# Layer 3 experts in 40 groups of 128 rows in place of 24 groups of 256, and one vector copy moved ahead in layer 1 attention

## The chip, the cores and the metric

The kernel runs on one core of one Trainium2 chip. Such a core has five engines with a queue of instructions each: TensorE (PE in the profile: matrix products into the accumulator memory PSUM; its weight loads are shown apart as PEld), VectorE (DVE), ScalarE (ACT), GpSimd (POOL) and SyncE (SP, which here only issues DMAs). Sixteen DMA engines move data between HBM and the on-chip memory. The engines wait for each other by semaphores, which the kernel's author wrote by hand. The metric is the device time in microseconds, a median over several runs.

## The reference, cut to what matters

The program is a tower of four layers over 8 sequences of 512 tokens (4096 rows) of width 192. Each layer is an attention part and a feed-forward part. Two places matter here.

Layer 1 attention replaces softmax by random features: q and k (12 heads of 16) are projected on 64 features, exponentiated, and the output is `phi(q) (phi(k)^T v) / (phi(q) sum phi(k))`, then an output projection, a residual and a layer norm.

The expert part that closes layer 3's "attn" half sends each token to one of 8 experts:

```python
gates = jax.nn.softmax(xt @ Wg + bg, axis=-1)
top1 = jnp.argmax(gates, axis=-1)
for e in range(E):                                   # E = 8
    h = jax.nn.gelu(xt @ W1[e] + b1[e], approximate=False)   # 192 -> 768
    y = h @ W2[e] + b2[e]                                    # 768 -> 192
    out = jnp.where((top1 == e)[:, None], y, out)
```

## The kernel before, in words

The stages follow each other with a barrier between them: embedding, layer 0 attention (names `l0a_`), layer 1 attention (`l1a_`), layer 1 experts (`l1f_`), layer 2 attention and experts (`l2a_`, `l2f_`), layer 3 router (`l3a_`), layer 3 experts (`l3m_`), the last router (`l4r_`) and the last experts (`l4m_`). In each stage every engine has its own straight list of instructions, written out by loops over batches or groups; that written order is the order of execution.

**Layer 1 attention** (`stage_l1_attention`, from L2090). A batch is one sequence of 512 tokens, `TB` = 4 tiles of 128. On VectorE, before iteration b's own work stands, at the end of iteration b - 1, the first layer norm of batch b + 2: `first_statistics` (L2474 to L2479, which ends in `l1a_veps`), then `first_norm` (L2489 and L2492), whose scale `l1a_rstd` GpSimd computes from `l1a_veps` at L2199. Iteration b opens with `copy_aT(b - 1)` (L2540), which copies the transposed attention result `l1a_ps_t` out of PSUM to `l1a_aT`, and `add_attended(b - 1)` (L2547). TensorE transposes in `turn_back` (L2344), then runs `query_features` (L2334) and then `project_out` (L2355), which needs `l1a_aT`, and after it `project` (L2284 to L2288) for the next batch and `key_values` (L2367), with products of 34 columns.

**Layer 3 router** (`token_router_stage`, from L3345). Each token gets a slot in a sorted list `d_l_xs` whose groups of `TG` times 128 rows belong to one expert each. There are `NG` = 32 / TG + 8 groups, enough for any split; all of them are computed, whether full or not. At the end five long VectorE operations (L3748, L3749, L3752 to L3754) and a short one (L3751) on one partition, with NG x 8 x 8 elements, give the expert of every group, which is stored to HBM and read by the next stage.

**Layer 3 experts** (`expert_stage`, from L3048, called at L4033 with the name `l3m`). Per group g:

- SyncE loads the rows x (three buffers), reads the expert's number from memory (L3105), and loads the first weight `w1` in three DMAs (L3110 to L3112, 768 KB, two buffers) and the second `w2` (L3116, 576 KB, three buffers) with the biases. In the queue's order L3116 of group g waits until the second product of group g - 3 is done; the biases follow, then x of group g + 2, then `w1` of group g + 1.
- GpSimd rounds `w1` to the short float format in which TensorE takes one pass (`w1h`, L3178), then forms the rest (`w1l`, L3180); VectorE does a small part of it (L3297).
- TensorE makes the first product with five rounded passes for each of 6 column blocks (L3215 to L3219; the moving operand has as many columns as the group has rows), transposes the rows of the next group (L3198, L3200), and makes the second product of the group before (L3229: per 128 rows 6 products with 192 columns, each of which stands as two records in the trace, since full precision takes two passes).
- ScalarE applies gelu (L3261), VectorE adds the bias (L3319), ScalarE stores.

So for one group TensorE's work in L3215 to L3219 grows with the group's rows only in the width of a product; the number of products, the weight transfers, the rounding and the DMA issues are per group, whatever its size.

Of the kernel before, what the change touches and what calls it, by code (L numbers as in the profile page):

```python
# [18 lines left out]
B, S, D = 8, 512, 192  # L19
# [2070 lines left out]
def stage_l1_attention(nc, A, h_in, h_out):  # L2090
# [14 lines left out]
    with ExitStack() as ctx:  # L2105
# [49 lines left out]
        with nc.Block() as block:  # L2155
# [312 lines left out]
            def _(dve):  # L2468
                c = Chain(dve, s_dve)

                def statistics(k, src):

                    for t in range(TB):
                        c.mark(dve.bn_stats(stats[:, k, t, :], src[:, t, 0:D]))  # L2474
                    c.wait()
                    for t in range(TB):
                        c.mark(dve.bn_aggr(mv[:, k, t, :], stats[:, k, t, :]))
                    c.wait()
                    dve.tensor_scalar(veps[:, k], mv[:, k, :, 1], 1e-5, None, ALU.add).then_inc(s_var[k], 1)  # L2479

                def first_statistics(b):
                    dve.wait_ge(s_x[b % NB], (b // NB + 1) * 16)
                    statistics(0, x[:, b % NB])

                def first_norm(b):
                    u = b % NB
                    dve.wait_ge(s_rstd[0], b + 1)
                    for t in range(TB):
                        c.mark(dve.tensor_scalar(y[:, u, t, 0:D], x[:, u, t, :], mv[:, 0, t, 0:1], rstd[:, 0, t:t + 1],  # L2489
                                                 ALU.subtract, ALU.mult))  # L2490
                    c.wait()
                    c.link(dve.tensor_copy(y[:, u, :, D:2 * P], y[:, u, :, P:D]))  # L2492
                    dve.sem_inc(s_y, 1)

                def copy_xT(b):
                    dve.wait_ge(s_t, b + 1)
                    if b >= 2:
                        dve.wait_ge(s_xs, b - 1)
                        dve.wait_ge(s_v, 2 * (b - 1))
                    dve.tensor_copy(xT[:, b % 2], ps_t[:]).then_inc(s_tc, 1)  # L2500

                def low_qk(b):
                    u = b % 2
                    for k in range(QK):
                        src = ps_t[:, k] if k < 2 else ps_a[:]
                        dve.wait_ge(s_sq, QK * b + k + 1)
                        dve.tensor_tensor(tl[:, u, k], src, th[:, u, k].bitcast(F32), ALU.subtract).then_inc(s_tl, 1)

                def copy_v(b):
                    if b >= 1:  # L2510
                        dve.wait_ge(s_kv, b)
                    for r, src in enumerate((ps_a, ps_b)):
                        dve.wait_ge(s_v, 2 * b + r + 1)
                        dve.tensor_copy(v1[:, 2 * r:2 * r + 2, :, 0:DH],
                                        src[:, 0:2 * D].rearrange("p (t h d) -> p t h d", t=2, h=H)).then_inc(s_vc, 1)

                def mask_kv(b):
                    dve.wait_ge(s_kv, b + 1)
                    if b >= 1:
                        dve.wait_ge(s_num, 2 * b)  # L2520
                    dve.tensor_tensor(kv[:], ps_b[:, 0:NP * 2 * V1].rearrange("p (n f) -> p n f", n=NP),
                                      bcast(kvmask[:].unsqueeze(1), [P, NP, 2 * V1]), ALU.mult).then_inc(s_kvc, 1)

                def attended(b):
                    if b >= 1:
                        dve.wait_ge(s_t2, b)
                    for r, src in enumerate((ps_a, ps_b)):
                        dve.wait_ge(s_num, 2 * b + r + 1)
                        frac = src[:, 0:2 * H * V1].rearrange("p (t h f) -> p t h f", t=2, h=H)
                        dn = den[:, 2 * r:2 * r + 2, :]  # L2530
                        c.link(dve.tensor_scalar(dn, frac[:, :, :, DH], 1e-6, None, ALU.add))
                        c.link(dve.reciprocal(dn, dn))
                        dve.tensor_tensor(att[:, 2 * r:2 * r + 2], frac[:, :, :, 0:DH],
                                          bcast(dn.unsqueeze(3), [P, 2, H, DH]), ALU.mult).then_inc(s_att, 1)

                def copy_aT(b):
                    dve.wait_ge(s_t2, b + 1)
                    if b >= 1:
                        dve.wait_ge(s_pr, 2 * b)
                    dve.tensor_copy(aT[:], ps_t[0:KP]).then_inc(s_tc2, 1)  # L2540

                def add_attended(b):
                    dve.wait_ge(s_yb, b + 1)
                    for r, src in enumerate((ps_a, ps_b)):
                        dve.wait_ge(s_pr, 2 * b + r + 1)
                        to = y[:, b % NB, 2 * r:2 * r + 2, 0:D]
                        dve.tensor_tensor(to, to, src[:, 0:2 * D].rearrange("p (t d) -> p t d", t=2),  # L2547
                                          ALU.add).then_inc(s_pa, 1)
                    dve.wait_ge(s_pa, 2 * (b + 1))
                    statistics(1, y[:, b % NB])  # L2550

                def second_norm(b):
                    u, full = b % 2, [P, TB, D]
                    dve.wait_ge(s_rstd[1], b + 1)
                    if b >= 2:
                        dve.wait_ge(s_out[u], b // 2 * 16)
                    for t in range(TB):
                        c.mark(dve.tensor_scalar(o[:, u, t, :], y[:, b % NB, t, 0:D], mv[:, 1, t, 0:1], rstd[:, 1, t:t + 1],
                                                 ALU.subtract, ALU.mult))
                    c.wait()  # L2560
                    c.link(dve.tensor_tensor(o[:, u], o[:, u], bcast(gb[:, 0:1, :], full), ALU.mult))
                    dve.wait_ge(s_xb, b + 1)
                    dve.tensor_tensor(o[:, u], o[:, u], x[:, b % NB], ALU.add).then_inc(s_o, 1)
# [26 lines left out]
                first_norm(2)  # L2590
                for b in range(B):
                    if b >= 1:
                        copy_aT(b - 1)
                        add_attended(b - 1)
                    if b + 1 < B:
                        low_qk(b + 1)
                    if b >= 1:
                        second_norm(b - 1)
                    mask_kv(b)
                    if b + 2 < B:  # L2600
                        copy_xT(b + 2)
                    if b + 1 < B:
                        copy_v(b + 1)
                    attended(b)
                    if b + 3 < B:
                        first_statistics(b + 3)
                        first_norm(b + 3)
                copy_aT(B - 1)
                add_attended(B - 1)
                second_norm(B - 1)  # L2610
# [1412 lines left out]


def stage_l3(nc, A, h_in, h_out):
    E3, TG3 = 8, 2
    NG3 = NT // TG3 + E3
    E4, TG4 = 16, TB
    ys3 = nc.dram_tensor("d_l3_ys", (NG3 * TG3 * P, D), F32).ap()
    eid = nc.dram_tensor("d_l3_eid", (1, NG3), I32).ap()  # L4030
    with nc.sbuf_tensor("l3_res", [P, NT, D], F32) as res, nc.sbuf_tensor("l3_slot", [P, NT], I32) as slot:
        token_router_stage(nc, A, h_in, A["d_l3_xs"], eid, res, slot, NG3, TG3)
        expert_stage(nc, A, "l3m", A["d_l3_xs"], ys3, A["L3_attn_W1"], A["L3_attn_W2"], A["L3_attn_b1"], A["L3_attn_b2"],  # L4033
                     ACT.Gelu, NG3, TG3, eid_d=eid)
        switch_router_stage(nc, A, ys3, A["d_l4_xs"], res, slot, h_out)
        expert_stage(nc, A, "l4m", A["d_l4_xs"][0:E4 * TG4 * P], None, A["L3_ffn_wi"], A["L3_ffn_wo"], None, None, ACT.Relu,
                     E4, TG4, rows_out=h_out)
# [20 lines left out]


STAGES = (stage_l0, stage_l1_attention, stage_l1_ffn_l2_attention, stage_l2_ffn, stage_l3)  # L4060


# [85 lines left out]
```

## Time and profile before

| what | value |
|---|---|
| device time, median of 3 runs | 4044.79 us (4040.0 to 4048.97) |
| profiled execution, own time | 4030.71 us |
| its span (first to last instruction) | 4028.6 us |
| mean granted TensorE clock | 0.873 of full |
| PE, PEld busy | 3272.3 us (81%), 2431.2 us (60%) |
| DVE, POOL, ACT busy | 2408.0, 1964.1, 1784.1 us |
| layer 1 attention | about 1455 to 1764 us of the span |
| layer 3 experts | about 3395 to 3606 us of the span |

"Busy" sums the durations of an engine's instructions; a wait in front of an instruction is shown in brackets behind its row in a timeline, with what ended it. In rows the first number is the start in us from the span's start, the second the duration in us.

### The profile page before, as it was taken

To read this page: it belongs to the slowest core of one execution; us is meant where nothing else is said; L and a number is where in the kernel's file an instruction comes from. 1 tells how busy PE (TensorE), PEld (TensorE's weight loads), DVE (VectorE), ACT (ScalarE), POOL (GpSimd) and SP (SyncE) were. 2 spreads that over 40 slices of the span, in tenths; PEclk is the share of its full clock that TensorE was granted. 3 is DMA by queue.
4 is the path that set the end of the run, shared out by engine and by line. 5 is a ranking of instruction groups with operands and counts; after the bars stand their busy time and mean duration, and the time that the engine had idled before them with its cause. 6 is when DMAs were issued, how large, how long until landed. Compare 5 with 4: busy or idle time off the path is not lost. (4 is left out here: it accounts for less than half of the span.)

```text
span 4028.6 us, 54266 instructions
## 1 busy us (share of the span) xinstructions
PE 3272.3 (81%) x17970; PEld 2431.2 (60%) x17970; DVE 2408.0 (60%) x5510; ACT 1784.1 (44%) x3665; POOL 1964.1 (49%) x2808
## 2 busy tenths in 40 slices
PE   4630599999997669969998899999997765977798
PEld 3530355555554658858887455555556665977697
DVE  5679458888886955544444577777762385227221
ACT  2689248888887822312221333333322231432222
POOL 5538247777775544411212465555543133546443
PEclk8555699999998989969998899999998865995899
DMA  4210311111102210031411010010005302853542
GB/s 106 56 28 13 89 25 25 25 25 25 25 17 75 64 52 25 9 86 57 153 32 33 16 23 18 18 18 18 13 9 155 91 28 78 230 167 106 165 140 78
DMA packets 290996, 243.20 MB, mean 60 GB/s; under 512 B 135884, under 2 KB 252643, under 8 KB 290154
## 3 DMA queue, kind: packets, MB, share of 16 engines
q1 hardware_dynamic: 250928, 189.16, 17.3%
q10 hardware_dynamic: 26992, 26.02, 2.1%
q0 software_dynamic: 12800, 24.55, 2.1%
q8 instruction: 147, 2.41, 0.3%
q14 instruction: 129, 1.06, 0.1%
HBM read 157.17 MB, written 85.87 MB: 60 GB/s over the span
## 5 line engine op out<-in xcount | busy, mean ns | idle before, releaser
L741 ACT ACTIVATE l0a_junk<-l0a_ax,l0a_mid 128x768 bf16<-128x768 f32 x448 | 414.7, 927 | 108.6 <-POOL l0a_mid L401 91.6
L1460 ACT ACTIVATE l2a_prob<-l2a_ps_s 128x512 f32<-128x512 f32 x384 | 208.7, 595 | 422.5 <-PE l2a_ps_s L1336 422.5
L892 DVE TENSOR_SCALAR_CACHE_REDUCE l0a_junk<-l0a_ax,l0a_mid 128x768 bf16<-128x768 f32 x320 | 313.0, 1008 | 31.0 <-POOL l0a_mid L401 23.3
L1209 POOL TENSOR_TENSOR l2a_total<-l2a_total,l2a_prob 128x512 f32<-128x512 f32 x192 | 240.9, 1278 | 151.1 <-ACT l2a_prob L1460 151.1
L1509 DVE TENSOR_REDUCE l2a_nmax<-l2a_ps_m 128x1 fp32r<-128x512 f32 x384 | 244.0, 677 | 84.5 <-PE l2a_ps_m L1315 83.5
L859 DVE TENSOR_REDUCE l0a_nmax<-l0a_ps_m 128x2 fp32r<-128x1024 f32 x192 | 234.2, 1220 | 56.9 <-PE l0a_ps_m L541 56.9
L573 PE MATMUL l0a_ps_o<-l0a_prob,l0a_v 128*64 128x512 f32 x768 | 212.6, 633 | 39.6 <-ACT l0a_outT L729 39.6
L376 POOL TENSOR_TENSOR l0a_total<-l0a_total,l0a_prob 128x1024 f32<-128x1024 f32 x96 | 228.0, 2375 | 15.6 <-ACT l0a_prob L722 15.1
L722 ACT ACTIVATE l0a_prob<-l0a_ps_s 128x1024 f32<-128x1024 f32 x192 | 193.7, 1009 | 68.1 <-PE l0a_ps_s L562 68.1
L1209 POOL TENSOR_TENSOR l2a_total<-l2a_prob 128x512 f32<-128x512 f32 x96 | 120.8, 1279 | 185.9 <-ACT l2a_prob L1460 185.9
L1348 PE MATMUL l2a_ps_o<-l2a_prob,l2a_v 128*64 128x512 f32 x768 | 206.5, 617 | 1.3 <-DVE l2a_att L1525 1.0
L136 ACT ACTIVATE emb_junk<-emb_mag,emb_mid 128x192 bf16<-128x192 f32 x432 | 189.4, 446 | 8.9 <-DVEq L1890 7.8
L1517 DVE RECIPROCAL l2a_rinv<-l2a_ps_o 128x256 f32<-128x256 f32 x96 | 167.9, 1751 | 35.3 <-PE l2a_ps_o L1359 35.3
L2886 ACT ACTIVATE l1f_sg<-l1f_ps_g 128x512 f32<-128x512 f32 x96 | 57.6, 600 | 282.8 <-PE l1f_ps_g L2826 282.3
L3010 DVE TENSOR_TENSOR l1f_hT<-l1f_sg,l1f_ps_u 128x512 f32<-128x512 f32 x96 | 66.0, 688 | 180.4 <-PE l1f_ps_u L2826 177.6
L376 POOL TENSOR_TENSOR l0a_total<-l0a_prob 128x1024 f32<-128x1024 f32 x48 | 114.3, 2381 | 89.1 <-ACT l0a_prob L722 89.1
L1247 PE MATMUL l2a_ps_p<-l2a_xs,l2a_Wm 128*128 128x512 f32 x480 | 140.5, 424 | 14.4 <-POOL l2a_xs L1189 14.4
L1992 PE MATMUL emb_ps_t<-emb_ident,emb_y 128*96 128x128 f32 x64 | 14.1, 404 | 156.6 <-DVE emb_y L1896 156.6
L2836 PE MATMUL l1f_ps_d<-l1f_Wd,l1f_hT 128*128 128x192 f32 x768 | 133.3, 331 | 2.3 <-DVEq L2977 2.3
L1975 PE MATMUL emb_ps_e<-emb_g,emb_ident 128*128 128x192 f32 x192 | 73.0, 553 | 74.1 <-issue 62.2
L2836 PEld LDWEIGHTS l1f_ps_d<-l1f_Wd,l1f_hT 128*128 128x128 f32 x768 | 129.9, 194 | 5.3 <-issue 2.7
L3261 ACT ACTIVATE l4m_hT<-l4m_ps_h 128x512 f32<-128x512 f32 x96 | 57.4, 598 | 168.0 <-PE l4m_ps_h L3219 168.0
(749 smaller groups left out, 9612.9 us busy)
## 6 DMA issues: line engine op xcount, KB each, us to landing
l3m_w<-in_L_attn_W_dram SPq DMA_DIRECT2D x24, 576.0 KB, 4.1
d_l_xs<-l1f_zeros ACTq DMA_DIRECT2D x1, 12352.0 KB, 39.5
d_l0a_att<-l0a_o SPq DMA_DIRECT2D x7, 1536.0 KB, 5.4
l3m_w<-in_L_attn_W_dram SPq DMA_DIRECT2D x24, 384.0 KB, 4.4
l3m_w<-in_L_attn_W_dram SPq DMA_DIRECT2D x48, 192.0 KB, 5.3
l4m_w<-in_L_ffn_wo_dram SPq DMA_DIRECT2D x16, 576.0 KB, 3.9
l4m_rt<-d_l_xs SPq DMA_DIRECT2D x16, 388.0 KB, 4.7
l0a_shift<-l0a_nmax SPq DMA_DIRECT2D x384, 0.5 KB, 2.0
```

The costliest lines, as they stand in the source:

```text
L136: return act.activation(w["junk"][:, t], ax[:, t, :], ACT.Sign, bias=w["mid"][:, t:t + 1], scale=-1.0, accum_out=w["cnt"][:, t:t + 1])
L376: pool.tensor_tensor(to, pr[:, :, 0, :] if k == 1 else to, pr[:, :, k, :], ALU.add).then_inc(s_sum, 1)
L573: m = pe.matmul(ps_o[bank(head), 0, :], v[:, b % 2, k, 2 * n + head, :], prob[:, j % 2, head, k, :], start=(k == 0), stop=(k == TB - 1))
L722: act.activation(prob[:, j % 2, :, t, :], ps_s[:], ACT.Exp, scale=DH ** -0.5).then_inc(s_p, 1)
L741: return act.activation(junk[:, t], ax[:, b % 2, t, :], ACT.Sign, bias=mid[:, b % 2, t:t + 1], scale=-1.0, accum_out=cnt[:, b % 2, t:t + 1])
L859: dve.tensor_reduce(nmax[:, j % 2, :, t], ps_m[:], AX.X, ALU.max, negate=True).then_inc(s_nm, 1)
L892: return dve.tensor_scalar(junk[:, t], ax[:, b % 2, t, :], mid[:, b % 2, t:t + 1], None, ALU.is_ge, ALU.add, accum_out=cnt[:, b % 2, t:t + 1])
L1209: pool.tensor_tensor(to, pr[:, 0, :] if k == 1 else to, pr[:, k, :], ALU.add).then_inc(s_sum, 1)
L1348: m = pe.matmul(ps_o[bank(head), 0, :], v[:, b % 2, k, 2 * n + head, :], prob[:, j % 2, head, k, :], start=(k == 0), stop=(k == TB - 1))
L1460: act.activation(prob[:, j % 2, head, t, :], ps_s[:, head], ACT.Exp).then_inc(s_p, 1)
L1509: dve.tensor_reduce(nmax[:, j % 2, head, t:t + 1], ps_m[:, head], AX.X, ALU.max, negate=True).then_inc(s_nm, 1)
L2836: m = pe.matmul(ps_d[:, t, 0:D], hT[:, e % 2, k, t * P:(t + 1) * P], Wd[:, e, k, :], start=(k == 0), stop=(k == C - 1))
```

## The change

Two edits. In layer 1 attention, VectorE's `first_statistics(b + 2)` and `first_norm(b + 2)` are written in iteration b in place of the end of iteration b - 1, and `copy_aT(b - 1)` now stands between them; this concerns the five iterations b = 1 to 5. In stage_l3, a group of the layer 3 experts is one tile of 128 rows and no longer two, so NG3 = 32 / 1 + 8 = 40. Both the router (its slot arithmetic and the list of experts) and `expert_stage` take the new sizes.

```diff
--- before.py
+++ after.py
@@ -2590,7 +2590,11 @@
                 first_norm(2)
                 for b in range(B):
                     if b >= 1:
+                        if b + 2 < B:
+                            first_statistics(b + 2)
                         copy_aT(b - 1)
+                        if b + 2 < B:
+                            first_norm(b + 2)
                         add_attended(b - 1)
                     if b + 1 < B:
                         low_qk(b + 1)
@@ -2602,9 +2606,6 @@
                     if b + 1 < B:
                         copy_v(b + 1)
                     attended(b)
-                    if b + 3 < B:
-                        first_statistics(b + 3)
-                        first_norm(b + 3)
                 copy_aT(B - 1)
                 add_attended(B - 1)
                 second_norm(B - 1)
@@ -4023,7 +4024,7 @@
 
 
 def stage_l3(nc, A, h_in, h_out):
-    E3, TG3 = 8, 2
+    E3, TG3 = 8, 1
     NG3 = NT // TG3 + E3
     E4, TG4 = 16, TB
     ys3 = nc.dram_tensor("d_l3_ys", (NG3 * TG3 * P, D), F32).ap()
```

On VectorE in layer 1 attention, one of the five places; `l1a_aT` is the transposed attention result, `l1a_y` with L2489 and L2492 the first norm of a later batch:

```order
 L2477 BN_AGGR l1a_mv<-l1a_stats 128x2 x4
 L2479 TENSOR_SCALAR l1a_veps<-l1a_mv 128x4
+L2540 COPY l1a_aT<-l1a_ps_t 96x1024
 L2489 TENSOR_SCALAR l1a_y<-l1a_x,l1a_mv,l1a_rstd 128x192 x4
 L2492 COPY l1a_y<-l1a_y 128x4x64
-L2540 COPY l1a_aT<-l1a_ps_t 96x1024
 L2547 TENSOR_TENSOR l1a_y<-l1a_y,l1a_ps_a 128x2x192
 L2547 TENSOR_TENSOR l1a_y<-l1a_y,l1a_ps_b 128x2x192
```

One instruction, the copy, moves past the five of the norm; no instruction is added or dropped there, and the statistics stay in their place in the list.

On TensorE in the layer 3 experts, the end of one group's first product, the transposes for the next group and the second product of the group before, in the kernel before:

```order
L3218 MATMUL l3m_ps_h<-l3m_xh,l3m_w1h 128x256
L3219 MATMUL l3m_ps_h<-l3m_xh,l3m_w1l 128x256
L3198 MATMUL l3m_ps_t<-l3m_ident,l3m_x 128x128 x2
L3200 MATMUL l3m_ps_t<-l3m_ident,l3m_x 128x128 x2
L3229 MATMUL l3m_ps_y<-l3m_w,l3m_hT 128x192 x12
L3215 MATMUL l3m_ps_h<-l3m_xh,l3m_w1h 128x256
```

The same place in the changed kernel, where the lines stand one further down:

```order
L3219 MATMUL l3m_ps_h<-l3m_xh,l3m_w1h 128x128
L3220 MATMUL l3m_ps_h<-l3m_xh,l3m_w1l 128x128
L3199 MATMUL l3m_ps_t<-l3m_ident,l3m_x 128x128
L3201 MATMUL l3m_ps_t<-l3m_ident,l3m_x 128x128
L3230 MATMUL l3m_ps_y<-l3m_w,l3m_hT 128x192 x6
L3216 MATMUL l3m_ps_h<-l3m_xh,l3m_w1h 128x128
```

A group keeps its 30 products of the first kind, each half as wide, and has half the transposes and half the second product; there are 40 such groups in a row and no longer 24.

## Rows read from the trace of the kernel before

**Rows 1.** Windows: busy us (instructions) per engine, clock, DMA; router's end, experts' middle.

```profile
core 0: us, PE busy (x) PEld busy (x) DVE busy (x) ACT busy (x) POOL busy (x), PEclk, DMA share, GB/s
3380.00:3395.00 15.00, 0.00 (x0) 0.00 (x0) 11.64 (x20) 0.00 (x0) 7.62 (x4) 0.50 0.07 26
...
3480.00:3540.00 60.00, 59.86 (x439) 59.55 (x438) 16.74 (x29) 25.40 (x53) 30.23 (x23) 1.00 0.82 240
```

**Rows 2.** Timeline of layer 1 attention around one output projection.

```profile
1551.23 0.17 DVE L2479 TENSOR_SCALAR l1a_veps<-l1a_mv 128x4 f32<-128x4 f32 x1
...
1551.48 1.02 POOL L2199 TENSOR_TENSOR l1a_rstd<-l1a_veps,l1a_mhalf 128x4 f32<-128x4 f32 x1 [6.21 <-DVE l1a_veps L2479]
...
1552.53 1.25 DVE L2489 TENSOR_SCALAR l1a_y<-l1a_x,l1a_mv,l1a_rstd 128x192 f32<-128x192 f32 x4 [1.13 <-POOL l1a_rstd L2199]
...
1554.32 1.22 DVE L2540 COPY l1a_aT<-l1a_ps_t 96x1024 f32<-96x1024 f32 x1 [0.21 <-DVE l1a_y L2492]
...
1555.59 1.57 PE L2355 MATMUL l1a_ps_a<-l1a_Wp,l1a_aT 96*128 96x192 f32 x8 [3.24 <-DVE l1a_aT L2540]
```

**Rows 3.** Waits of layer 1 attention: total us, times, longest.

```profile
PE l1a_ps_a L2355 <- DVE l1a_aT L2540: 17.5, 6, 3.2
```

**Rows 4.** Timeline of the same place in iteration 6, where no norm stands.

```profile
1694.78 1.22 DVE L2540 COPY l1a_aT<-l1a_ps_t 96x1024 f32<-96x1024 f32 x1 [1.28 <-PE l1a_ps_t L2344]
...
1696.06 1.57 PE L2355 MATMUL l1a_ps_a<-l1a_Wp,l1a_aT 96*128 96x192 f32 x8
```

**Rows 5.** Windows of layer 1 attention, columns as in rows 1.

```profile
1557.00:1560.00 3.00, 3.00 (x12) 2.81 (x12) 1.16 (x3) 0.00 (x0) 0.00 (x0) 0.57 0.01 3
```

```profile
1533.00:1537.00 4.00, 4.00 (x20) 4.00 (x20) 3.63 (x5) 0.00 (x0) 0.42 (x2) 0.57 0.21 63
```

**Rows 6.** Timeline, TensorE, one group of the layer 3 experts.

```profile
3481.26 0.42 PE L3215 MATMUL l3m_ps_h<-l3m_xh,l3m_w1h 128*128 128x256 f32 x1
...
3484.98 0.38 PE L3198 MATMUL l3m_ps_t<-l3m_ident,l3m_x 128*128 128x128 f32 x2
...
3485.42 4.07 PE L3229 MATMUL l3m_ps_y<-l3m_w,l3m_hT 128*128 128x192 f32 x24
3489.63 0.36 PE L3215 MATMUL l3m_ps_h<-l3m_xh,l3m_w1h 128*128 128x256 f32 x1
```

**Rows 7.** Timeline, TensorE, full-precision products of 34 and of 128 columns.

```profile
1573.67 1.50 PE L2382 MATMUL l1a_ps_a<-l1a_kv,l1a_qp 128*128 128x34 f32 x12
```

```profile
706.52 2.00 PE L587 MATMUL l0a_ps_o<-l0a_one,l0a_total 128*128 128x128 f32 x16
```

**Rows 8.** Timeline, SyncE's queue, from w2 to the last part of w1.

```profile
3473.66 0.34 SPq L3116 DMA_DIRECT2D l3m_w<-in_L_attn_W_dram  x1
...
3478.12 0.55 SPq L3112 DMA_DIRECT2D l3m_w<-in_L_attn_W_dram  x1
```

**Rows 9.** Timeline, GpSimd, the rounding of that w1.

```profile
3485.35 1.47 POOL L3178 CAST l3m_w1h<-l3m_w 128x1536 fp32r<-128x1536 f32 x1 [5.27 <-DMA l3m_w<-in_L_attn_W_dram]
3487.00 2.53 POOL L3180 TENSOR_TENSOR l3m_w1l<-l3m_w,l3m_w1h 128x768 fp32r<-128x768 f32 x1 [0.18 <-POOL l3m_w1h L3178]
```

**Rows 10.** DMA issues, 3420 to 3600: count, KB each, median us to landing.

```profile
l3m_w<-in_L_attn_W_dram SPq DMA_DIRECT2D x40, 192.0 KB, 5.1
```

**Rows 11.** Timeline, GpSimd, the rounding for groups 1 and 2 of the stage.

```profile
3412.12 1.47 POOL L3178 CAST l3m_w1h<-l3m_w 128x1536 fp32r<-128x1536 f32 x1 [3.04 <-DMA l3m_w<-in_L_attn_W_dram]
...
3419.22 1.47 POOL L3178 CAST l3m_w1h<-l3m_w 128x1536 fp32r<-128x1536 f32 x1 [2.71 <-DMA l3m_w<-in_L_attn_W_dram]
```

**Rows 12.** Timeline, VectorE, results of groups 0, 1 and 23.

```profile
3426.08 0.56 DVE L3319 TENSOR_TENSOR l3m_o<-l3m_ps_y,l3m_b 128x384 f32<-128x384 f32 x1 [2.39 <-PE l3m_ps_y L3229]
3434.01 0.56 DVE L3319 TENSOR_TENSOR l3m_o<-l3m_ps_y,l3m_b 128x384 f32<-128x384 f32 x1 [2.39 <-PE l3m_ps_y L3229]
...
3605.67 0.56 DVE L3319 TENSOR_TENSOR l3m_o<-l3m_ps_y,l3m_b 128x384 f32<-128x384 f32 x1 [4.32 <-PE l3m_ps_y L3229]
```

**Rows 13.** Timeline, VectorE, first of five long operations on the experts' list.

```profile
3382.08 1.74 DVE L3748 TENSOR_TENSOR l3a_ga<-l3a_count,l3a_base 1x1536 f32<-1x1536 f32 x1
```

## Prediction

> **What bounds the kernel now.** I read the busy windows first, then the waits, then the timelines of TensorE, GpSimd and SyncE's queue. The two edits lie in stages with a barrier behind each, so their effects add up.
>
> In the middle of the layer 3 experts TensorE has no idle time: 59.86 of 60 us, at the full clock, with the DMA engines 82% busy [rows 1]. The results of two groups stand 7.93 us apart [rows 12]. But the supply of weights is only just in time. The queue issues w2 at 3473.66, when the second product of a group ends, and the last part of the next w1 at 3478.12 [rows 8]; GpSimd starts on this w1 at 3485.35 and ends at 3489.53 [rows 9]; TensorE's product with it starts at 3489.63, a little late [rows 6]. So there is a loop over three groups: end of one second product, issue, transfer, rounding, and then TensorE's own group, after which the next w2 may be issued. It takes now 4.46 + 7.23 + 4.18 + 7.93 = 23.8 us in this slow case, exactly three groups of 7.93. Most groups have a quicker transfer (median 5.1 us to landing for a part of w1 [rows 10], against 7.23), so that TensorE decides.
>
> In layer 1 attention TensorE decides too, with a hole of 3.24 us in front of the output projection [rows 2]. 17.5 us are lost there in six waits [rows 3]; five of them are the full ones.
>
> **The copy moved in layer 1.** Today VectorE finishes the statistics at 1551.40, waits for GpSimd's root until 1552.5, makes the norm, and only then copies, from 1554.32 to 1555.54 [rows 2]. The copy needs nothing of the norm. Iteration 6 has no norm there: the copy starts as soon as the transposes are done, takes 1.22 us, and TensorE goes straight on, 1.28 us after the copy began [rows 4]. After the change the copy starts at about 1551.45, as the statistics end, and TensorE starts at 1552.73 in place of 1555.59: 2.86 us, five times, 14.3 us. The norm then runs while TensorE makes the first half of the projection (1.57 us [rows 2]) and partly while it makes the second; what is late next is the addition L2547, by some tenths, and TensorE needs that only after the next projection. So nothing of the 14.3 is given back. If the norm did delay TensorE in full, nothing would be left, which is the upper end (0).
>
> The clock adds something. After the pause TensorE ran with a granted clock of 0.57 in the mean, that is mostly at 1.2 GHz, from 1557 to 1560 [rows 5], busy all the time. With the hole down to 0.4 us this should mostly go. Half speed over 3 us costs 1.3 to 1.5 us. But 0.57 is also granted at 1533 to 1537, behind no hole, after a stretch of narrow products (the second row of the group). I take 1 us in each of the five places: 5 us. Sum for layer 1: **19 us less**, between 0 and 24.
>
> **The router.** The list of experts has 40 x 64 elements in place of 24 x 64. One of the five long operations takes 1.74 us for 1536 elements [rows 13]; at 2560 it would be 2.90, so 5 x 1.16 = 5.8 us more, and some 0.6 for the short one. The first window shows that nothing runs on TensorE here [rows 1], and the next stage's weight loads need the list. GpSimd's scatters hide a little. **6 us more**, between 3 and 7.
>
> **The experts, per group, on TensorE.** The first product's 30 products start 0.12 us apart now: (3484.98 - 3481.26) / 30 = 0.124, the first one's start included [rows 6]. What one of 128 columns takes, no row shows for this format. Bounds: 0.064, if it went with the columns and were half of it; and the price of full precision at 128 columns, two records each, 2.00 / 8 = 0.25, or 0.24 without the last one's tail [rows 7]. The nearest row for the middle is the 34-column product: 12 records in about 1.42 us (1.50 with the tail), 0.118 each, however narrow [rows 7]. I read it as the time of loading 128 x 128 four-byte weights, which the rounded format has to load as well. I take 0.118: halving the width saves nothing. So 30 x 0.118 = 3.54; the second product half of (3489.63 - 3485.42), less its wait, 1.96; transposes half of 0.44, 0.22; changes between them 0.15. In sum **5.87 us per group**, against 7.93.
>
> The Trainium skill ("TensorE: Matmul & The Clock Gate", back-to-back issue gap) gives 81 ns for a product of 128 columns in a stream of weight loads and products. By that the first product would be 2.43 us, the group 4.8, and the time some 13 us shorter than my forecast; the 34-column row above speaks for 0.118 with these four-byte weights.
>
> **The experts, supply.** Per group nothing gets smaller but x and the stored result: w1, w2, the roundings (1.47 and 2.53 us, 4.18 from start to end [rows 9]) and the issues stay. TensorE at 5.87 would finish before its weights come, so the loop over three groups decides: 4.46 from w2's issue to w1's last [rows 8], the transfer, 4.18, and 5.87 of TensorE. For the transfer I have 5.1 [rows 10] and 7.23 as the long case [rows 8, 9]; the last part of a burst is slower than the middle one, so I take 6.0. (4.46 + 6.0 + 4.18 + 5.87) / 3 = 20.5 / 3 = 6.84 us per group; with 5.1 it is 6.5, with 7.23 it is 7.25. The DMA engines were busy for 0.82 x 7.93 = 6.5 us per group [rows 1]; a tenth of the bytes goes, 5.9, still below 6.84 but no longer far, so the transfers get no quicker. GpSimd with some 4.6 us per group doesn't decide.
>
> TensorE now idles about 1 us of 6.84 and is more than half of its time in narrow products. The clock fell behind a pause and behind narrow products in layer 1 [rows 5]. I add 0.3 us per group for stretches at half clock: **7.15**. Without any it is 6.84; if the whole stage ran at 1.2 GHz, TensorE would take about 11.4 per group, which I hold for unlikely, since each slow stretch in layer 1 is short.
>
> **The experts, sum.** The beginning hardly changes: group 1's weights are rounded at 3416.3 and group 2's at 3423.4 (the starts [rows 11] plus 4.18). Group 1 on TensorE takes 5.87 + 1.7 at half clock (before: until 3426.08 [rows 12], 9.8 in place of 7.93), to 3423.9; groups 2 and 3 take 5.87 each, to 3435.6. Then 36 groups at 7.15, 257.4 us, to 3693.0, and 3 us for the last second product, 3696, against 3605.67 [rows 12]: **90 us more**. With 6.84 it is 79, with 6.5 it is 67.
>
> **Total.** -19 + 6 + 90 = +77 us. The profiled execution took 4030.71 us (span 4028.6), so it would become 4108; the median of the runs lies 14.1 us above it, and the difference is added to the median: 4044.8 + 77 = **4122 us**.
>
> **Rivals.**
>
> *The short format loses its speed below 256 columns.* All of its products in this kernel's code have 256 columns or more, so nothing shows that 128 work as well. At the full-precision price of 0.24 [rows 7] the first product takes 7.2 us and the group 7.2 + 0.22 + 1.96 + 0.15 = 9.5; then TensorE decides and weights come early. From 3423.4 on 38 groups make 361 us, plus 3 for the end and up to 4 for group 1: 3791, 186 more than now. 186 + 6 - 19 = +173: 4218 us. A price of 0.22 gives 4195. Against it: only the equal weight bytes. Chance 0.22.
>
> *Supply is quicker.* If transfers take 5.1 or less, or the products go at 0.064 (group 4.25, loop (14.6 + 4.25) / 3 = 6.3), with no clock loss: 36 x 6.3 = 227, 58 more for the experts, total +45: 4090 us. For it: x and the result are halved. Chance 0.15.
>
> *The work goes with the rows* (the other side). 40 groups of 128 are 5120 rows and no longer 6144. If TensorE's time per row stayed and the supply kept up, a group would take 3.97 us, the stage 24 x 7.93 - 40 x 3.97 = 31.5 us less, and the total -31.5 + 6 - 19 = -45: 4000 us. It decides once the loop over three groups falls below 11.9 us. Against it: GpSimd's 4.18 us and 5.9 us of DMA per group alone are more than 3.97, and the products may not be cheaper. Chance 0.02. An end between this and the others, within the noise, needs the experts at about 5.2 us per group, below the DMA engines' 5.9: 0.01.
>
> **How the numbers follow.** The likeliest case has 0.60, with a range of its own from 4100 to 4150 (transfer 5.1 to 7.2, clock loss 0 to 0.6 us per group, layer 1 from -8 to -24). With the quick supply below and the dear product above, the range is 4088 to 4210. A measurement of this kernel can tell about 0.2%, 8 us, from no change. Faster 0.02, same 0.01, slower 0.97.
>
> **What would show it.** In the profile after: L3319 every 7.1 us with the wait of L3216 on GpSimd's `w1l` (or the DMA behind it) as the new largest of TensorE in that stage; if results come every 9 us or more with no such wait, the format's price was wrong. Starts of L3217 to L3220 0.118 us apart, or not. L2355 without its 3.24 us wait, in five places; a wait at L2367 on `l1a_y` instead would contradict me. L3748 with 2.9 us. A clock of 1.00 through 3440 to 3600 would take the allowance away; 0.5 throughout would put the stage above all of my cases.

## The result and the profile after

The changed kernel takes 4145.35 us (median of 3 runs, 4143.04 to 4148.84) against 4044.79: 100.6 us more, a ratio of 1.026 (95% interval 1.0236 to 1.0284). The forecast was 4122 in a range from 4088 to 4210. Measured a second time, it took 4137.97 against 4040.74: 1.0249 (1.0219 to 1.0278).

The profiled execution has a span of 4143.6 us, 115 more than before. By stage, from its first to its last instruction:

| stage | before | after |
|---|---|---|
| layer 1 attention | 319.4 | 318.5 |
| layer 3 router | 206.7 | 212.4 |
| layer 3 experts | 210.3 | 316.9 |

No other stage is over 4 us apart, so nearly everything lies in the experts, and in this pair of profiles the layer 1 edit has given nothing. The windows of the profile after say more (each line gives a stretch of time, what the engines were busy in it, the granted clock, the DMA engines' share and GB/s); the first is layer 1 attention, the second the middle of the experts (columns in the order of [rows 1]):

```profile
1480.00:1720.00 240.00, 237.66 (x1728) 216.48 (x1726) 120.85 (x281) 74.67 (x146) 112.18 (x101) 0.87 0.05 16
...
3450.00:3650.00 200.00, 177.63 (x1208) 174.15 (x1209) 51.04 (x108) 68.62 (x192) 111.32 (x81) 0.87 0.81 228
```

In the kernel before, the same 240 us of layer 1 had TensorE busy for less and a better clock:

```profile
1480.00:1720.00 240.00, 223.06 (x1721) 204.49 (x1720) 118.46 (x281) 73.09 (x142) 107.77 (x96) 0.93 0.05 16
```

The holes are filled (237.66 us busy and no longer 223.06), and the granted clock is 0.87 where it was 0.93. The order of [rows 2] reads now, at one of the five places:

```profile
1593.85 0.17 DVE L2479 TENSOR_SCALAR l1a_veps<-l1a_mv 128x4 f32<-128x4 f32 x1
1593.92 1.22 DVE L2540 COPY l1a_aT<-l1a_ps_t 96x1024 f32<-96x1024 f32 x1
...
1595.15 1.25 DVE L2489 TENSOR_SCALAR l1a_y<-l1a_x,l1a_mv,l1a_rstd 128x192 f32<-128x192 f32 x4
...
1595.20 1.57 PE L2355 MATMUL l1a_ps_a<-l1a_Wp,l1a_aT 96*128 96x192 f32 x8 [0.23 <-DVE l1a_aT L2540]
```

The copy follows the statistics at once, and TensorE waits 0.23 us where it waited 3.24 [rows 2]; at no other of the five places does it wait longer. Over the stage the waits at this line are (total us, times, longest), against 17.5 us in six [rows 3]:

```profile
PE l1a_ps_a L2355 <- DVE l1a_aT L2540: 1.8, 3, 1.3
```

In the experts, TensorE's waits in the profile after are these:

```profile
PE l3m_ps_h L3216 <- POOL l3m_w1l L3181: 40.6, 15, 9.2
PE l3m_ps_t L3199 <- POOL l3m_x L3175: 24.8, 1, 24.8
```

The second is the start of the stage. The first is the wait for weights that the forecast named; 9.2 us of it fall at the start too, where the kernel before has 7.9, and the rest, some 31 us in 14 waits, is new but for 3 us. The results no longer come at an even pace. Six of them from VectorE's timeline (L3320 is L3319 of before):

```profile
3571.80 0.36 DVE L3320 TENSOR_TENSOR l3m_o<-l3m_ps_y,l3m_b 128x192 f32<-128x192 f32 x1 [0.91 <-PE l3m_ps_y L3230]
3578.66 0.36 DVE L3320 TENSOR_TENSOR l3m_o<-l3m_ps_y,l3m_b 128x192 f32<-128x192 f32 x1 [0.22 <-DVE l3m_xh L3291]
3590.36 0.36 DVE L3320 TENSOR_TENSOR l3m_o<-l3m_ps_y,l3m_b 128x192 f32<-128x192 f32 x1 [2.54 <-PE l3m_ps_y L3230]
3595.86 0.36 DVE L3320 TENSOR_TENSOR l3m_o<-l3m_ps_y,l3m_b 128x192 f32<-128x192 f32 x1 [0.91 <-PE l3m_ps_y L3230]
3603.67 0.36 DVE L3320 TENSOR_TENSOR l3m_o<-l3m_ps_y,l3m_b 128x192 f32<-128x192 f32 x1 [0.22 <-DVE l3m_xh L3291]
3614.82 0.36 DVE L3320 TENSOR_TENSOR l3m_o<-l3m_ps_y,l3m_b 128x192 f32<-128x192 f32 x1 [1.99 <-PE l3m_ps_y L3230]
```

The distances are 6.9, 11.7, 5.5, 7.8 and 11.2 us. 5.5 is TensorE without a wait at full clock; behind the 11.7 and 11.2 stand a wait and a group at half clock. The windows around 3600 show how one comes about (same columns):

```profile
3595.00:3600.00 5.00, 5.00 (x43) 5.00 (x42) 0.36 (x1) 2.48 (x7) 0.00 (x0) 1.00 1.00 278
3600.00:3604.60 4.60, 1.32 (x9) 1.02 (x7) 1.80 (x4) 0.00 (x0) 4.00 (x3) 0.89 0.94 262
3604.70:3614.00 9.30, 9.30 (x41) 9.30 (x42) 1.53 (x3) 2.59 (x7) 6.37 (x6) 0.51 0.56 165
```

TensorE waits 3.4 us for the rounding of w1, while GpSimd rounds. Then its clock is at its lower level, 1.2 GHz, nearly throughout the group that follows (0.51 in the mean of 9.3 us without a break). The next group's first product starts 9.8 us after this one's, where it is 5.5 at 2.4 GHz.

The distance of two narrow products at full clock is 0.11 us, so the price of a product was a little better than the 0.118 of the forecast:

```profile
3485.93 0.28 PE L3218 MATMUL l3m_ps_h<-l3m_xh,l3m_w1l 128*128 128x128 f32 x1
3486.05 0.27 PE L3219 MATMUL l3m_ps_h<-l3m_xh,l3m_w1h 128*128 128x128 f32 x1
3486.16 0.27 PE L3220 MATMUL l3m_ps_h<-l3m_xh,l3m_w1l 128*128 128x128 f32 x1
3486.27 0.28 PE L3216 MATMUL l3m_ps_h<-l3m_xh,l3m_w1h 128*128 128x128 f32 x1
```

And the router's first long operation, 1.74 us before [rows 13]:

```profile
3386.74 2.81 DVE L3749 TENSOR_TENSOR l3a_ga<-l3a_count,l3a_base 1x2560 f32<-1x2560 f32 x1
```

### The profile page after: what moved, and what is told of

Same layout as the page of the kernel before. It is cut to its first block and busy times, and to the rows that moved or that the text cites. A ratio compares the mean times of both kernels' runs of the same rounds, so it can differ in the third digit from the quotient of the medians.

```text
span 4143.6 us, 55738 instructions
## 1 busy us (share of the span) xinstructions
PE 3368.1 (81%) x18338; PEld 2519.1 (61%) x18338; DVE 2432.5 (59%) x5574; ACT 1801.8 (43%) x3777; POOL 2032.4 (49%) x2856
## 5 line engine op out<-in xcount | busy, mean ns | idle before, releaser
L3262 ACT ACTIVATE l3m_hT<-l3m_ps_h,l3m_b 128x128 f32<-128x128 f32 x240 | 88.1, 367 | 196.6 <-PE l3m_ps_h L3220 193.1
```

## The experiments

Two things were open. Had the layer 1 edit really given nothing, or had something taken it back in this one profile? And what makes a group 7.57 us: the order of the queue, the bytes, or the clock? (7.57 is the mean distance between the results of group 2 and group 37 in the profile after; the same measure is called the pace below.)

**e1: the layer 1 edit alone.** The changed kernel with the groups as before:

```diff
-    E3, TG3 = 8, 1
+    E3, TG3 = 8, 2
```

> The layer 1 edit alone, the experts in groups of 256 as before. Theory A (the hole in front of the output projection was lost time): 14 to 19 us less than before, 4026 to 4031. Theory B (the clock takes back what the hole gives, as in the one profile of the changed kernel, where layer 1 attention took 317.7 us against 318.6 with all five holes gone but 65 us at half clock between 30 and 312 us of the stage against 61 before): within 5 us of before. In both the profile shows L2355 without its 3.2 us waits.

Measured: 4024.13 us against 4046.98, ratio 0.9944 (0.9925 to 0.9963): 23 us less, between 15 and 30. Theory B falls. Theory A's 14 to 19 us lie in the lower part of the interval, below the median. In its profile layer 1 attention takes 311.9 us with a granted clock of 0.90 in the same window of 240 us:

```profile
1480.00:1720.00 240.00, 237.94 (x1808) 216.68 (x1807) 120.68 (x284) 76.64 (x150) 107.35 (x96) 0.90 0.05 16
```

**e2: the groups of 128 rows alone.** The kernel before with the last part of the diff.

> The 128-row groups alone, layer 1 as before. The profiles give 106.6 us for the expert stage and 5.7 for the router, so 105 to 113 us more than before if the edits add up (theory A of layer 1 says that the changed kernel is then 14 to 19 us faster than this one, theory B that it is within 5 us of it).

Measured: 4158.11 us, ratio 1.0279 (1.0253 to 1.0304): 111 us more. Router 212.2 us, experts 311.2 us at a pace of 7.40. The changed kernel's two ratios, 1.026 and 1.0249, are lower by 0.0019 and 0.0030. That is less than e1's 0.0056, but the intervals allow the two parts to add up (1.0279 - 0.0056 = 1.0223; the interval of e10 begins at 1.0219). The surprise is in the part that this kernel shares with the one before: layer 1 attention, with the same instructions in the same order, took 340.2 us here and 319.4 there.

```profile
1480.00:1720.00 240.00, 228.37 (x1655) 208.36 (x1651) 113.40 (x274) 72.12 (x140) 102.86 (x94) 0.86 0.05 14
```

So the two profiles of the comparison were unlike ones. All profiles of this study that have the layer as it was, and as it was edited:

| layer 1 attention | stage, us | mean |
|---|---|---|
| as before (before, e2, e5, e6) | 319.4, 340.2, 330.0, 332.1 | 330.4 |
| edited (after, e1, e3, e4, e7, e10) | 318.5, 311.9, 303.4, 319.8, 303.1, 304.8 | 310.3 |

Each row spreads over 17 to 21 us, and the means are 20 us apart. The profile before was the quickest of its kind, the profile after one of the slowest of its own.

What the edit itself is worth can be read from pairs with the same granted clock over the stage. At 0.86 (before) and 0.85 (e10) the stage took 319.4 and 304.8 us, 14.6 apart; at 0.81 (e6 and after) it took 332.1 and 318.5, 13.6 apart. So with the clock alike the edit is worth about 14 us, the size of the hole.

**e3: w1 issued ahead of w2's wait.** In SyncE's queue of the layer 3 experts:

```diff
+                    if early and g >= 2:
+                        if g + 1 < NG:
+                            load_w1(g + 1, number(g + 1))
+                        e = number(g)
+                    else:
+                        e = number(g)
+                        load_w1(g, e)
                     u = g % NX
                     if g >= NX:
                         sp.wait_ge(s_y, g - NX + 1)
```

> The changed kernel, but in SyncE's queue of the layer 3 experts w1 of group g + 1 is issued ahead of w2 of group g, so that it no longer stands behind the wait for the second product of group g - 3. If the loop issue, transfer, rounding, TensorE over three groups sets the pace (7.57 us per group in the profile), the loop is now rounding, issue, transfer, rounding over two groups, (3 + 5.4 + 4.2) / 2 = 6.3, and TensorE at 5.5 plus clock losses: 6.3 to 6.8 per group, 30 to 50 us less than the changed kernel. If the DMA engines set it, the pace stays at 7.4 or more and less than 8 us are gained.

Measured: 4078.0 us, ratio 1.0082 (1.006 to 1.0104), 60 to 67 us less than the changed kernel in its two measurements, more than the 30 to 50 that were expected. The pace is 5.83 us, so the loop over two groups that was worked out ahead, 6.3, was too long. The stage takes 255.1 us. TensorE's waits for `w1l` are gone but for one at the start:

```profile
PE l3m_ps_h L3229 <- POOL l3m_w1l L3194: 9.6, 1, 9.6
```

and in the middle of the stage the DMA engines are at 0.99, while TensorE is busy for 145.72 of 150 us and its clock is at 0.98:

```profile
3450.00:3600.00 150.00, 145.72 (x1130) 144.72 (x1129) 54.18 (x103) 58.52 (x179) 107.55 (x77) 0.98 0.99 288
...
3465.00:3495.00 30.00, 30.00 (x244) 30.00 (x243) 14.70 (x22) 13.18 (x38) 22.72 (x17) 1.00 0.98 290
```

The second window shows TensorE without a pause beside DMA engines at 0.98. Of the 35 distances between the results of groups 2 and 37, 24 are 5.5 us, TensorE's own. So TensorE sets the pace in most groups, and the DMA engines, though nearly full, do not hold it back there. The 0.34 us above 5.49 are two groups of 8.8 us with a low stretch each, and 6.0 us in seven waits for ScalarE's gelu, which itself waits for the biases:

```profile
ACT l3m_hT L3275 <- DMA l3m_b<-in_L_attn_b_dram: 86.7, 28, 4.6
```

**e4: the columns streamed twice.** The changed kernel, with each product of the first kind made 256 columns wide by reading the same 128 twice:

```diff
-                        out, cols = ps_h[:, (g * C + c) % 4, 0:N], slice(c * P, (c + 1) * P)
-                        pe.matmul(out, w1h[:, u, 0, cols], xh[:, u, 0], start=True, stop=False)
+                        out, cols = ps_h[:, (g * C + c) % 4, 0:rep * N], slice(c * P, (c + 1) * P)
+                        out = out.rearrange("p (a f) -> p a f", a=rep)
+                        pe.matmul(out, w1h[:, u, 0, cols], twice(xh[:, u, 0]), start=True, stop=False)
...
```

> The changed kernel, but each product of 128 columns in the first product of the layer 3 experts streams its columns twice (256 columns, the second half is used by nobody). If narrow products let the clock fall, the granted clock of the stage rises from 0.86 to over 0.95 and the stage gets 10 to 25 us shorter although TensorE has more columns; each product then takes 0.119 us in place of 0.107, 0.36 us more per group. If the pauses let it fall, the clock stays below 0.92 and the time is the same or up to 10 us longer.

Measured: 4107.75 us, ratio 1.0144 (1.0122 to 1.0167): 30 to 38 us less than the changed kernel in its two measurements, with more work for TensorE. The stage is 31 us shorter (286.0), more than the 10 to 25 expected, the pace 6.75, and the clock does not fall in the middle of the stage at all, although TensorE still stands still for a tenth of the time, as in the changed kernel:

```profile
3450.00:3600.00 150.00, 135.04 (x1007) 131.13 (x1005) 41.67 (x90) 57.00 (x161) 94.27 (x68) 1.00 0.89 254
```

Two things qualify this. The pauses are more evenly spread: in these 150 us one is as long as 2.4 us and the others are under 2, in the changed kernel four are of 2.0 to 2.5 us. And two pauses of 2.5 us near the end of e4's stage are each followed by a low stretch, one of them from 3630 to 3633.4:

```profile
3630.00:3633.40 3.40, 3.40 (x18) 3.40 (x17) 0.95 (x1) 1.18 (x4) 2.70 (x2) 0.50 0.87 215
```

Wide products make low stretches rarer and shorter (two of 3.4 us behind the start, against nine of 3.4 to 10.2 us in the changed kernel); they don't rule them out.

**e5: small transfers.** e2 with only 16 partitions of each weight transfer from group 3 on, so an eighth of the bytes of w2 and of w1's large part, and a quarter of its small parts; the rest is computed with old weights, so its result is not the program's.

```diff
+                    n = 16 if name == "l3m" and g >= 3 else P
+                    h = min(n, HALF)
+                    sp.dma_start(w1[0:n, u, 0], w1_d[e][0:n]).then_inc(s_w1[u], 16)
...
+                    sp.dma_start(w2[0:n, u], w2_d[e][0:n]).then_inc(s_w2[u], 16)
```

> Layer 1 as before, groups of 128 rows in layer 3; from group 3 on only 16 of 128 partitions of w1 and w2 are transferred (an eighth of the bytes; the computation then uses old weights in the rest), with all issues and waits in place. With the transfers gone as a limit, the loop over three groups is 4.5 + 2.5 + 4.2 + 5.3 = 16.5, 5.5 us per group, the same as TensorE's own 5.3 to 5.5: a pace of 5.5 to 6.0 if the clock holds, and up to 7 if narrow products alone let it fall. If the order of the queue and not the bytes is what costs, the pace stays above 6.5 whatever the clock.

Measured (one run, 4080.93 us): pace 5.58 us, and the clock holds, with the columns as narrow as in the changed kernel, since the pauses are gone:

```profile
3450.00:3600.00 150.00, 149.03 (x1185) 147.66 (x1185) 51.20 (x108) 66.64 (x189) 112.41 (x82) 1.00 0.39 95
```

With e4 this shows what takes the clock in the middle of the stage. Wide products with pauses keep it almost always (e4), narrow products without pauses keep it (e5), narrow products with pauses lose it again and again (after, e2). Once the clock is low, narrow products also leave it low for longer. At the start of the stage it stays at 0.50 for 31 us in e5 and in the changed kernel, the last 10 of them without any pause of TensorE, and for 17 us in e4, where one more stretch of 3.4 follows:

```profile
3433.00:3443.00 10.00, 10.00 (x44) 10.00 (x44) 1.54 (x3) 2.59 (x7) 7.26 (x6) 0.50 0.12 32
```

The run also shows that the order of the queue costs only together with the time that the transfers take.

**e6: early w1 and the columns twice**, on the layer 1 of before.

> Layer 1 as before, groups of 128 rows in layer 3, with w1 issued early and the columns streamed twice. Early w1 alone gave a pace of 5.83 us at a stage clock of 0.925, doubled columns alone 6.75 at 0.952. If early w1 left the DMA engines as the limit (my estimate was 5.9 us of DMA per group), this stays at 5.8 to 6.0; if TensorE was the limit there, it is TensorE's 5.7 at full clock, and the clock is 0.96 or more.

Measured (one run, 4094.57 us): pace 5.94 us, experts 254.2 us, clock 1.00, DMA engines at 1.00:

```profile
3450.00:3600.00 150.00, 147.60 (x1117) 146.23 (x1116) 47.88 (x101) 57.61 (x179) 106.42 (x76) 1.00 1.00 282
```

TensorE and the DMA engines are both full, so the pace alone doesn't part them. The distances do: 24 of 35 are 5.76 or 5.77 us here, where 24 are 5.5 in e3. The pace of most groups moved with TensorE's width (0.28 us for 30 products) and not with the bytes, which are the same. Beside e3 the run also repeats e4's finding: e3 lost the clock behind both of its waits of 1.4 us, e6 did not behind its one.

**e7: the layer 1 edit, groups of 256 rows, early w1.**

> The layer 1 edit, groups of 256 rows, and w1 issued early: 0 to 3 us less than the layer 1 edit alone (0.9944 of before), since in groups of 256 rows TensorE waits only rarely for weights: 0.993 to 0.995 of before.

Measured: ratio 0.994 (0.9919 to 0.996), which is e1's. The expert stage takes 208.3 us (e1: 207.5). Early w1 gives nothing where TensorE sets the pace.

**e8: the 34-column products of layer 1 streamed twice**, on top of e7:

```diff
+                            out = ps_b[:, 0:2 * NP * 2 * V1].rearrange("p (r n) -> p r n", r=2)
...
+                                          bcast(pair.unsqueeze(1), [P, 2, 2 * V1]),
```

> The kernel of the run before it, and in layer 1 attention the products of 34 columns of key_values (L2368) stream their columns twice, into a second half of the bank that nobody reads. Each costs the same 0.107 to 0.118 us, as the weight load sets it. If narrow products make the clock fall in layer 1, the half-speed time between the second batch and the seventh shrinks and the stage gets 3 to 10 us shorter; if not, nothing changes (within 2 us).

Measured: ratio 0.9933 (0.9911 to 0.9954). Layer 1 attention took 301.1 us in its profile and 315.5 in that of e9, which has the same code there: inside the spread of the edited row of the table. No effect is shown, and with this spread one of 3 us could not be.

**e9: 23 groups of 256 rows**, on top of e8:

```diff
-    NG3 = NT // TG3 + E3
+    NG3 = NT // TG3 + E3 - 1
```

(and the last stores are awaited by their true number, since 23 is odd).

> The kernel of run e8 with 23 groups of 256 rows in place of 24: sum over 8 experts of ceil(n/256) is at most (4096 + 8 x 255) / 256 = 23.97, so 23 always do. One group less is 7.93 us of TensorE in the stage, and the router's list shrinks by a 24th of its 9 us: 8 us less than e8, 0.991 to 0.992 of before if the intervals allow to see it; the expert stage in the profile 200 to 201 us in place of 208.8.

Measured: 4005.07 us against 4040.74, ratio 0.9915 (0.9893 to 0.9936). The expert stage is 200.9 us, the 7.9 less that were expected. It is quicker than both that were compared, and has the lowest median of the study; its ratio and e8's (0.9911 to 0.9954) overlap, so only the stage shows what the missing group is worth.

**e10: the changed kernel again.**

> The changed kernel once more, beside its parts: the groups alone gave 1.0279 of before and the layer 1 edit alone 0.9944. If the edits add up, 1.0223; the first measurement was 1.026 (1.0236 to 1.0284). Theory: layer 1 attention's time depends on how long the clock stands at half speed there, which differs from execution to execution of the same instructions, so the new profile's layer 1 attention can lie anywhere from 303 to 320 us, and the expert stage at 311 to 317.

Measured: ratio 1.0249 (1.0219 to 1.0278). Layer 1 attention 304.8 us this time, experts 316.2 us at a pace of 7.54. So the time of the experts repeats within 1 us, and that of layer 1 moved by 14 us between two executions of one program.

## Why the prediction was right or wrong

- **The hole in layer 1 (14.3 us less).** Right. The wait fell from 17.5 us to 1.8, the norm ran beside the projection, and nothing downstream took it back. At equal granted clock the stages are 13.6 and 14.6 us apart. The sum for layer 1 of -19 stands against -23 (-15 to -30) in e1 and -20 in the means of the profiles. That 5 us of clock came on top of 14 is not shown: the half-clock time in this stage varies by more than that from execution to execution.
- **The router (6 us more).** Right: 5.7 us, with 2.81 us for an operation where 2.90 was worked out.
- **The price of a 128-column product (0.118 us, as the 34-column one).** Right in kind: halving the width saved hardly anything, 0.11 us against 0.12. TensorE's share of a group was 5.5 us and not 5.87. That loading the weights is what sets this price, as the forecast read it, no run here parts from other causes. The rival in which the short format loses its speed at 128 columns would have put these starts 0.24 apart and is out. The Trainium skill ("TensorE: Matmul & The Clock Gate", back-to-back issue gap) has 81 ns for a product of 128 columns in a stream of weight loads and products. With the four-byte weights of these rows it is 0.11 us at full clock, so the measurement decides.
- **The loop over three groups (6.84 us without clock losses).** The mechanism is right, its size partly by luck. In e4 the terms close: 4.24 (w2's issue to w1's last) + 5.32 (transfer) + 4.18 (rounding) + 0.34 (wait for TensorE's turn) + 6.10 (TensorE, from the group's first product to the end of the next second product) = 20.2 us in the mean of groups 5 to 37, 6.73 per group, and the pace is 6.75. e3, which cuts the loop, has 5.83. But the transfer, put at 6.0, took 5.3 us in e4 and in the changed kernel alike, and e4's TensorE term is longer, through its wide products, than the changed kernel's at full clock (5.8, counted in the same way). With 4.39, 5.26 and 4.04 in the profile after and 5.8 of TensorE the loop is 19.5 us, 6.5 per group and not 6.84.
- **The DMA floor (5.9 us per group).** Not borne out. e3 has groups at 5.5 us, with the DMA engines at 0.98 and TensorE without a pause; that its mean, 5.83, lies near 5.9 is chance. What late transfers cost there is at most the 6.0 us of waits behind the biases, 0.17 us per group.
- **The clock allowance (0.3 us per group).** This is the term that was mis-sized. It is 0.8 us at least: 7.57 in the changed kernel against 6.75 in e4, and about 1 us against the loop of 6.5 above. I had taken both causes from layer 1, pauses and narrow products, but weighed each by itself as short. Here they come together: behind the start the clock fell in nine stretches over some 36 groups, six of them 10.2 us long, and so not for 3 us but for about a whole group. The forecast's ground, that each slow stretch in layer 1 is short, held in the one profile it was read from, where between 1480 and 1730 us none is over 6.8 us long. The same instructions in e2 had stretches of up to 13.7 us (from 1546 to 1560). The loop's term too large and this one too small offset each other in part.
- **The sum for the experts (90 more).** 107. From group 2's result to the last it took 273.1 us (3721.93 - 3448.86) where the forecast has 36 x 7.15 + 3 = 260.4: 12.7 more. The other 4 us fell at the start, where the clock was at half speed for 31 us, against 15 and 3.4 in the kernel before.
- **The total (+77).** +101 and, measured again, +97. The experts are 17 of the missing 22 us; what is left is within the spread of layer 1.
- **"The work goes with the rows"**, the other side: nothing of it. 5120 rows took 317 us, 6144 rows took 210.

## What to carry to other kernels

Before groups are made smaller, list what is paid per group whatever its size: here 1.3 MB of weights, 4.2 us of rounding, seven DMA issues and 30 products of TensorE, which cost nearly as much with 128 columns (0.11 us) as with 256 (0.12). A queue that issues the next weights behind a wait for an old result makes a loop; its length over the number of groups in flight is a floor of the pace, and it can be worked out before anything is run. A DMA share near 1 doesn't yet say that the DMA engines hold the others back: look for an engine that waits for them. And where one stage's time depends on the granted clock, one profile per version is not a comparison: several runs and several profiles are, or two profiles with the same granted clock in the stage.

## What the runs showed of the hardware

- In the middle of layer 3's experts the clock fell neither for narrow products at full occupancy (e5, 1.00) nor for pauses between wide ones (e4, 1.00), but for both together (0.87). Late in e4's stage it fell twice, for 3.4 us each, behind pauses of 2.5 us. Streaming columns that nobody needs made the stage 31 us shorter.
- Narrow products without a pause didn't bring a low clock back within 10 us (e5, 3433 to 3443, 0.50).
- Layer 1 attention of one and the same program took 318.5 and 304.8 us in two executions (after, e10), and the unedited one 319.4 to 340.2 in four kernels, by the share of time at half clock. Low stretches also appear where TensorE has no hole at all. In the profile after, ahead of the place that was edited:

```profile
1500.00:1509.00 9.00, 9.00 (x76) 8.42 (x76) 3.16 (x5) 1.08 (x2) 5.20 (x7) 1.00 0.01 2
...
1511.00:1528.00 17.00, 17.00 (x99) 14.88 (x98) 5.93 (x20) 2.95 (x6) 4.14 (x3) 0.51 0.00 1
```

  What decides whether such a stretch occurs in a given execution stays open; e8, which streamed the narrow products there twice, didn't settle it.
- A pass with a new 128 x 128 weight took 0.11 to 0.12 us at full clock in both formats: 0.118 with 34 columns and 0.12 with 128 in full precision (two records for a product) [rows 7], 0.11 with 128 and 0.12 with 256 in the rounded one.
